# First stage of a hybrid layer: new places in the engines' queues, B rows three pairs ahead, and the product with C rows in two halves

**Profile.** How to read it: one execution, slowest core, us unless ns; L and a number is a source line. 1 busy time by engine, 2 the same in 40 slices (tenths; PEclk the granted TensorE clock), 3 DMA queues, 4 the chain that set the end, 5 groups by cost and what they waited for, 6 DMA issues and landing times. The chain is left out here.

```text
span 476.8 us, 6111 instructions; the slowest of 8 cores (466.9 to 476.8 us)
## 1 busy us (share of the span) xinstructions
PE 373.2 (78%) x2016; PEld 268.6 (56%) x2016; DVE 282.3 (59%) x584; ACT 242.4 (51%) x535; POOL 199.6 (42%) x190
## 2 busy tenths in 40 slices
PE   0955887859566966556579977989999999879996
PEld 0743443526233633223269877955665766779995
DVE  0216547765679466678476654754544488568662
ACT  0364465446455654434124864554654478644553
POOL 2135763593449344665335555632100000053554
PEclk9976786679879987967799987975555699998998
DMA  8401110010101010110011000000000000000000
GB/s 127 167 1 33 34 34 0 0 35 0 33 0 34 1 33 1 33 33 1 0 41 60 2 0 2 0 0 2 1 1 1 1 2 2 1 1 0 1 14 11
DMA packets 4593, 8.87 MB, mean 19 GB/s; under 512 B 457, under 2 KB 1993, under 8 KB 4562
## 3 DMA queue, kind: packets, MB, share of 16 engines
q1 hardware_dynamic: 4562, 8.49, 6.8%
HBM read 8.22 MB, written 0.26 MB: 18 GB/s over the span
## 5 line engine op out<-in xcount | busy, mean ns | idle before, releaser
L560 PE MATMUL bank<-state_c,ident 128*128 128x512 f32 x128 | 90.5, 840 | 42.7 <-DVE state_c L634 42.7
L626 DVE TENSOR_TENSOR_SCAN drive_then_state<-bank,drive_then_state 128x512 f32<-128x512 f32 x64 | 75.4, 1211 | 42.3 <-POOL drive_then_state L616 21.6
L905 POOL TENSOR_TENSOR hidden_lo<-hidden,hidden_hi 128x512 fp32r<-128x512 f32 x44 | 57.0, 1298 | 92.4 <-ACT hidden_hi L884 92.4
L581 ACT ACTIVATE bank<-dt,a_neg 128x255 f32<-128x255 f32 x128 | 55.8, 468 | 40.2 <-DVE drive_then_state L626 39.8
L560 PEld LDWEIGHTS bank<-state_c,ident 128*128 128x128 f32 x128 | 29.1, 248 | 71.1 <-DVE state_c L634 48.3
L537 PE MATMUL bank<-bc_split,row_select 128*128 128x256 f32 x128 | 49.3, 488 | 21.4 <-ACT b_rows L570 21.4
L537 PEld LDWEIGHTS bank<-bc_split,row_select 128*128 128x128 f32 x128 | 27.3, 240 | 48.7 <-ACT b_rows L570 24.6
L821 PE MATMUL bank<-ffn_xT_hi,ffn_w_hi 128*128 128x256 f32 x176 | 53.2, 302 | 0.0
L822 PE MATMUL bank<-ffn_xT_hi,ffn_w_lo 128*128 128x256 f32 x176 | 51.2, 291 | 0.0
L823 PE MATMUL bank<-ffn_xT_lo,ffn_w_hi 128*128 128x256 f32 x176 | 51.1, 290 | 0.0
L884 ACT ACTIVATE hidden_hi<-hidden 128x512 fp32r<-128x512 f32 x44 | 27.8, 632 | 41.4 <-PE bank L840 41.2
(11 more groups left out here) (175 smaller groups left out, 720.9 us busy)
## 6 DMA issues: line engine op xcount, KB each, us to landing
ffn_w_raw<-in_wffn SPq DMA_DIRECT2D x11, 384.0 KB, 3.2
w_in_taps<-in_taps SPq DMA_DIRECT2D x2, 512.0 KB, 9.0
w_in<-in_win SPq DMA_DIRECT2D x2, 256.0 KB, 7.4
probs<-in_wqk SPq DMA_DIRECT2D x1, 512.0 KB, 3.7
row_params<-in_rows SPq DMA_DIRECT2D x1, 396.0 KB
stream<-in_x SPq DMA_DIRECT2D x2, 128.0 KB, 5.3
w_out<-in_wout SPq DMA_DIRECT2D x1, 256.0 KB
probs<-in_rel SPq DMA_DIRECT2D x1, 256.0 KB, 3.7
```

The costliest lines, as they stand in the source:

```text
L560: m = e.matmul(Y[:], ident[:], hc[:, g % 2, i, :], start=(j == 0 and i == 0), stop=(j == PAIRS - 1 and i == 1))
L581: m = e.activation(DECAY[q % 3][:, hh * C + 1:(hh + 1) * C], dt[:, k % 2, hh, 1:], ACT.Exp, scale=aneg[:, n:n + 1])
L626: e.tensor_tensor_scan(row_, DECAY[q % 3][:], row_, 0.0, ALU.mult, ALU.add).then_inc(scan_done, 1)
L905: e.tensor_tensor(hl[:, g % 2, :], hf[:, g % 3, :], f32(hh_[:, g % 2, :]), ALU.subtract).then_inc(lo_done, 1)
```

**Starting point.**

| | us |
|---|---|
| median of the runs | 476.36 (475.65 to 484.25) |
| the profiled execution: its own time | 478.62 |
| span of its slowest core | 476.8 |
| spans of the 8 cores | 466.9 to 476.8 |
| busy in the whole span: TensorE / VectorE / ScalarE / GpSimd | 373.2 / 282.3 / 242.4 / 199.6 |
| busy in 40 to 236 us: TensorE / VectorE / ScalarE / GpSimd | 135.0 / 127.9 / 97.6 / 111.8 |
| mean granted clock of TensorE in 40 to 236 us | 0.80 of full |

**Task.**

```python
u = silu(conv)                                   # (tokens, 256), z is gated later
dt, Bm, Cm = split(u @ xp_w.T, [8, 24])          # 16 columns each of B and C
dt = softplus(dt @ dt_w.T + dt_b)
A = -exp(A_log)                                  # (256, 16)
def step(h, inp):
    dt_t, B_t, C_t, u_t = inp
    h = exp(dt_t[:, :, None] * A) * h + (dt_t * u_t)[:, :, None] * B_t[:, None, :]
    return (h, einsum('bdn,bn->bd', h, C_t))
...
y = ys + u * Dskip
y = y * silu(z)
return y @ out_w.T                               # then layer norm, + residual
```

**Patch.** The spread of C rows for a pair goes ahead of the sum of the pair before; B rows get four buffers and are spread and copied three pairs ahead throughout; the product with the C rows is two instructions, one a state row, each with a semaphore; and side steps move to other places. The diff, with the places of the first stage cut to units 0 and 1 for GpSimd and unit 1 for ScalarE, TensorE and VectorE:

```diff
     "pe": {
...
-        ("m", 1): ((0.5, "pe_out", 0), (2.5, "pe_xT", 2), (3, "pe_conv", 2, 0), (3.5, "pe_conv", 2, 1),
-                   (4, "pe_z", 2), (4.5, "pe_xp", 2), (5, "pe_dt", 2),),
+        ("m", 1): ((0, "pe_out", 0), (2, "pe_xT", 2), (3, "pe_conv", 2, 0), (3, "pe_conv", 2, 1), (3, "pe_z", 2),
+                   (4, "pe_xp", 2), (4.5, "pe_dt", 2),),
...
     "act": {
...
-        ("m", 1): ((1.25, "act_split", 3), (2.5, "act_xT", 2), (4.25, "act_silu", 2), (5, "act_bc", 2),
-                   (5.25, "act_softplus", 2), (6.25, "act_split", 4),),
+        ("m", 1): ((1.25, "act_split", 3), (2.5, "act_xT", 2), (4.25, "act_silu", 2), (4.5, "act_bc", 2),
+                   (5.25, "act_softplus", 2), (6.25, "act_split", 4), (7.25, "act_split", 5),),
...
     "dve": {
...
-        ("m", 1): ((0.5, "dve_yg", 0), (1.25, "dve_post", 0), (2, "dve_stream", 0), (5.25, "dve_bc", 2),
+        ("m", 1): ((0.25, "dve_yg", 0), (1, "dve_post", 0), (2.25, "dve_stream", 0), (5, "dve_bc", 2),
                    (6, "dve_dt", 2),),
...
     "pool": {
...
-        ("m", 0): ((0.5, "pool_ln_in", 1), (0.5, "pool_lo_split", 0), (1.5, "pool_residual", 0),
-                   (1.5, "pool_lo_split", 1), (2.5, "pool_tap_weights", 1), (3.5, "pool_lo_split", 2),
-                   (6.5, "pool_a0", 1), (7.5, "pool_dtu", 1),),
-        ("m", 1): ((1.5, "pool_post", 0), (1.5, "pool_lo_split", 3), (3.5, "pool_residual", 1),
-                   (6.5, "pool_lo_split", 4), (7.5, "pool_dtu", 2),),
+        ("m", 0): ((0.5, "pool_residual", 0), (1.5, "pool_ln_in", 1), (2.5, "pool_lo_split", 0),
+                   (3.5, "pool_tap_weights", 1), (3.5, "pool_lo_split", 1), (7.5, "pool_a0", 1),
+                   (7.5, "pool_dtu", 1),),
+        ("m", 1): ((0.5, "pool_residual", 1), (0.5, "pool_lo_split", 2), (2.5, "pool_post", 0),
+                   (3.5, "pool_lo_split", 3), (7.5, "pool_dtu", 2),),
...
@@ -317,7 +317,7 @@
             first_decay, carried = sbm("first_decay", [P, NS, H]), sbm("carried", [P, 2, 2, H])
             w_taps = sbm("w_in_taps", [P, L, KC, DI])
             hc = sbm("state_c", [P, 2, 2, H * C])
-            bsb = sbm("b_rows", [P, 2, 2, C])
+            bsb = sbm("b_rows", [P, 4, 2, C])
             u, sz = sbm("u", [P, 2, H, C]), sbm("silu_z", [P, 2, H * C])
             dt, dtu = sbm("dt", [P, 2, H, C]), sbm("dtu", [P, 2, H, C])
             t1 = sbm("softplus", [P, H * C])
@@ -370,8 +370,8 @@
...
-        a0_done, first_decay_done, carry_done, mult_done, drive_done, scan_done, cmul_done, nsum_done = (sem(n) for n in (
-            "a0_product_done", "first_decay_done", "carry_done", "drive_product_done", "drive_done", "scan_done", "cmul_done", "nsum_done"))
+        a0_done, first_decay_done, carry_done, mult_done, drive_done, scan_done, cmul_first, cmul_done, nsum_done = (sem(n) for n in (
+            "a0_product_done", "first_decay_done", "carry_done", "drive_product_done", "drive_done", "scan_done", "cmul_first_done", "cmul_done", "nsum_done"))
...
@@ -553,10 +553,10 @@
         def pe_nsum(e, g):
 
             k, j = divmod(g, PAIRS)
-            e.wait_ge(cmul_done, g + 1)
             if j == 0:
                 wait(e, yg_done, k)
-            for i in range(2):
+            for i, done in enumerate((cmul_first, cmul_done)):
+                e.wait_ge(done, g + 1)
                 m = e.matmul(Y[:], ident[:], hc[:, g % 2, i, :], start=(j == 0 and i == 0), stop=(j == PAIRS - 1 and i == 1))
                 if j == 0 and i == 0:
                     for hh in range(H):
@@ -566,8 +566,8 @@
 
         def act_copy_b(e, g):
             e.wait_ge(repb_done, g + 1)
-            wait(e, drive_done, g - 1)
-            e.activation(bsb[:, g % 2].rearrange("p n t -> p (n t)"), PB[:], ACT.Copy).then_inc(bcopy_done, 1)
+            wait(e, drive_done, g - 3)
+            e.activation(bsb[:, g % 4].rearrange("p n t -> p (n t)"), PB[:], ACT.Copy).then_inc(bcopy_done, 1)
 
         def act_decay(e, q):
 
@@ -608,7 +608,7 @@
                 e.wait_ge(dtu_done, k + 1)
             e.wait_ge(bcopy_done, g + 1)
             over_n = dtu[:, k % 2].rearrange("p (o h) t -> p o h t", o=1).to_broadcast([P, 2, H, C])
-            over_h = bsb[:, g % 2].rearrange("p n (o t) -> p n o t", o=1).to_broadcast([P, 2, H, C])
+            over_h = bsb[:, g % 4].rearrange("p n (o t) -> p n o t", o=1).to_broadcast([P, 2, H, C])
             if chunk(k):
                 e.wait_ge(carry_done, carries + 1)
                 e.tensor_tensor(pair, over_n, over_h, ALU.mult).then_inc(mult_done, 1)
@@ -630,8 +630,9 @@
             e.wait_ge(repc_done, g + 1)
             e.wait_ge(scan_done, 2 * g + 2)
             wait(e, nsum_done, g - 1)
-            over_h = PC[:].rearrange("p (n o t) -> p n o t", n=2, o=1).to_broadcast([P, 2, H, C])
-            e.tensor_tensor(hc[:, g % 2].rearrange("p n (h t) -> p n h t", h=H), pair, over_h, ALU.mult).then_inc(cmul_done, 1)
+            for i, done in enumerate((cmul_first, cmul_done)):
+                over_h = PC[:, i * C:(i + 1) * C].rearrange("p (o t) -> p o t", o=1).to_broadcast([P, H, C])
+                e.tensor_tensor(hc[:, g % 2, i].rearrange("p (h t) -> p h t", h=H), pair[:, i], over_h, ALU.mult).then_inc(done, 1)
 
 
 
@@ -1273,20 +1274,16 @@
             pe_dt(e, 0)
 
             pe_rep_b(e, 0)
-            pe_rep_c(e, 0)
-            pe_rep_b(e, 1)
             for g in range(UNITS * PAIRS):
                 k, j = divmod(g, PAIRS)
-                if j < PAIRS - 2:
-                    pe_rep_b(e, g + 2)
                 h.run(e, M(k), j - 0.5)
+                pe_rep_c(e, g)
                 if g:
                     pe_nsum(e, g - 1)
-                    pe_rep_c(e, g)
+                for ahead in ((1, 2, 3) if g == 0 else (3,)):
+                    if g + ahead <= LAST_G:
+                        pe_rep_b(e, g + ahead)
                 h.run(e, M(k), j)
-                if j == PAIRS - 1 and g < LAST_G:
-                    pe_rep_b(e, g + 1)
-                    pe_rep_b(e, g + 2)
             pe_nsum(e, LAST_G)
             for ffn in range(2):
                 first, end = FP * CH * ffn, FP * CH * (ffn + 1)
@@ -1320,19 +1317,17 @@
             act_decay(e, 1)
             act_copy_b(e, 1)
             act_decay(e, 2)
+            act_copy_b(e, 2)
 
             for g in range(UNITS * PAIRS):
                 k, j = divmod(g, PAIRS)
-                if j < PAIRS - 2:
-                    act_copy_b(e, g + 2)
                 h.run(e, M(k), j)
                 for q in (2 * g + 3, 2 * g + 4):
                     if q < UNITS * NS:
                         act_decay(e, q)
                     h.run(e, M(k), j + (0.25 if q % 2 else 0.5))
-                if j == PAIRS - 1 and g < LAST_G:
-                    act_copy_b(e, g + 1)
-                    act_copy_b(e, g + 2)
+                if g + 3 <= LAST_G:
+                    act_copy_b(e, g + 3)
             for ffn in range(2):
                 first, end = FP * CH * ffn, FP * CH * (ffn + 1)
                 for g in range(first, end):
```

More of the change, by code:

```diff
@@ L147 @@
         ("f", 0): ((0, "pe_out", 3), (3, "pe_fx", 1), (4, "pe_logits", 1), (6, "pe_ct", 1),),
-        ("m", 0): ((2.5, "pe_xT", 1), (3, "pe_conv", 1, 0), (3.5, "pe_conv", 1, 1), (4, "pe_z", 1),
-                   (4.5, "pe_xp", 1), (5, "pe_dt", 1),),
-        ("m", 1): ((0.5, "pe_out", 0), (2.5, "pe_xT", 2), (3, "pe_conv", 2, 0), (3.5, "pe_conv", 2, 1),
-                   (4, "pe_z", 2), (4.5, "pe_xp", 2), (5, "pe_dt", 2),),
-        ("m", 2): ((0.5, "pe_out", 1), (2.5, "pe_xT", 3), (3, "pe_conv", 3, 0), (3.5, "pe_conv", 3, 1),
-                   (4, "pe_z", 3), (4.5, "pe_xp", 3), (5, "pe_dt", 3),),
-        ("m", 3): ((0.5, "pe_out", 2), (4, "pe_fx", 0), (4.5, "pe_logits", 0), (6, "pe_ct", 0),),
+        ("m", 0): ((2, "pe_xT", 1), (3, "pe_conv", 1, 0), (3, "pe_conv", 1, 1), (3, "pe_z", 1), (4, "pe_xp", 1),
+                   (4.5, "pe_dt", 1),),
+        ("m", 1): ((0, "pe_out", 0), (2, "pe_xT", 2), (3, "pe_conv", 2, 0), (3, "pe_conv", 2, 1), (3, "pe_z", 2),
+                   (4, "pe_xp", 2), (4.5, "pe_dt", 2),),
+        ("m", 2): ((0, "pe_out", 1), (2, "pe_xT", 3), (3, "pe_conv", 3, 0), (3, "pe_conv", 3, 1), (3, "pe_z", 3),
+                   (4, "pe_xp", 3), (4.5, "pe_dt", 3),),
+        ("m", 3): ((0, "pe_out", 2), (4, "pe_fx", 0), (5, "pe_logits", 0), (6, "pe_ct", 0),),
         ("f", 1): ((2, "pe_yt", 0), (4, "pe_ax", 0), (5, "pe_qk", 0, 0), (5, "pe_qk", 0, 1), (7, "pe_qk", 0, 2),
@@ L169 @@
                    (9, "act_bias", 0, 2), (10, "act_bias", 2, 2),),
-        ("m", 0): ((0.25, "act_split", 0), (1.25, "act_split", 1), (2.5, "act_xT", 1), (3.25, "act_split", 2),
-                   (4.25, "act_silu", 1), (5, "act_bc", 1), (5.25, "act_softplus", 1), (7, "act_a0", 1),),
-        ("m", 1): ((1.25, "act_split", 3), (2.5, "act_xT", 2), (4.25, "act_silu", 2), (5, "act_bc", 2),
-                   (5.25, "act_softplus", 2), (6.25, "act_split", 4),),
```

(31 more changed lines are left out.)

**Effect.** The edit saved 8.9% of the run time.

| | before | after |
|---|---|---|
| median of the runs, us | 477.01 | 437.56 (434.14 to 441.26) |
| ratio | | 0.9112, 95% interval 0.9066 to 0.9158 |
| span of the slowest core, us | 476.8 | 432.5 |
| first scan to first feed-forward matmul | 203.15 | 165.85 |
| from there to the first attention score read | 76.65 | 73.15 |

A forecast was written before the change was run, and what follows sets the result against it. The prediction took the order in which queues hand work over, not any engine's work, to set the first stage's pace. Terms of -19, -9 and +5 gave -23 us, less 4 about -19: 457 us, range 443 to 474.

The forecast's parts named there:

- the scans' wait for drives: First stage: VectorE's scans wait 38.2 us for GpSimd's drives; the forecast took about half of it away, 19 us.
- the wait for C: First stage: VectorE's products wait 14.3 us for TensorE's spread of C; moving it ahead of the summing matmuls removes 9.
- the split product: VectorE's product of a pair becomes two of 128x512, adding 149 ns a pair, 4.8 us over 32 pairs.
- waits that reappear elsewhere: An allowance of 4 us for removed waits that come back elsewhere, taken off the 23 us gain.
- The way to slower: TensorE's queue stops at the next unit's B spread in pair 5, up to 12 us at three unit ends: about 500 us.
- the early start of the sum: TensorE's sum could start earlier with the split product; forecast no gain, since the C spread queued before it needs both halves.
- Nothing behind the stage was to change: Everything after the first stage was to stay the same and only begin about 19 us earlier.

**Why the forecast had the direction right and half the size.**

The forecast subtracted separate waits: 19 us for half of the scans' wait for drives and 9 for the wait for C; it added 5 for the split product and 4 for waits that reappear elsewhere. That made 19 us off the kernel. Measured were 39.4 us by the medians, 37.3 of them in the stage.

**The main cause.** The gain is GpSimd's lead over the scans, which the old kernel lost at the low parts of the feed-forward weights. GpSimd's queue is in order: while its next drive stood behind them it waited 31.9 us at low parts whose high parts ScalarE had not written, since the old table asks for a low part only a quarter of a pair behind its high part, and ScalarE works through the next unit's steps and through decays that wait for the scans before it gets there. In the changed kernel a low part stands two and a quarter pairs behind, and none of the 11 was waited for. With only the 22 split entries put back at their old places the changed kernel took 475.05 us against 434.14 and 434.33, all of its gain lost; the stage grew from 165.85 to 205.5 us, GpSimd waited 61.7 us at low parts and the scans 47.8 us for drives instead of 10.6 (both with the 4.0 us before the stage's first scan).

**The step that failed: the size of the term for the drives.** The forecast named this mechanism, but took half of the 38.2 us away. The scans' wait fell to 6.6 us, so the term was 31.6 and not 19. Half was a guess, made because not each wait for a drive could be tied to a split. More of it could have been: between its drives of 110.97 and 127.72 us GpSimd did nothing but write one low part after a wait of 12.01 us, apart from two steps of 0.20 us, and the scans behind it then waited 3.61 and 2.73 us for drives. One stop of GpSimd is paid again by the scans behind it until the lead is rebuilt.

**A second term had the wrong sign.** Nothing reappeared elsewhere on VectorE: its waits for other things than drives and C fell from 14.1 to 10.3 us, where the forecast had 4 us more. In sum VectorE's waits fell by 31.6 (drives), 6.4 (C) and 3.8 (others) and its work grew by about 4, which makes 38 us, against 37.3 measured.

**The forecast also treated the edits as a sum.** They are not. The new places alone took 462.45 us (stage 12.65 us shorter than 203.15), the new order of the loops, with its four buffers of B rows and the split product, alone 473.23 (2.9 shorter), both 437.56 (37.3 shorter): 21.7 us exist only when both are there. A pair of rows passes a drive, a B copy, a C spread and the scans; with the places alone the drives waited 34.8 us for B copies and the products 28.3 us for C, and with the order alone GpSimd still waited 34.8 us at low parts. Each edit uncovers the wait that the other removes. Under the new places the order is worth 24.65 us (190.5 against 165.85). Undoing the B rows alone costs 10.5 of it, undoing the C order alone 6.05 and undoing the split -1.9; the other 10.0 were not taken apart further.

**C ahead of the sum: forecast 9 us, measured 6.** The wait fell from 14.3 to 7.9 us; with the spread put behind the sum it was 19.8 us, the stage 6.05 us longer and the time 443.69 us. The mechanism was right.

**The split product: forecast +5 us, measured about +2.** VectorE is busy 41.1 us with these products against 39.0. The forecast doubled the 684 ns of one instruction, but two in a row begin before the other has ended and take 1.28 us. With one instruction the stage was 1.9 us shorter; the timed runs (431.83 and 433.71 us against 434.14 and 434.33) point the same way and do not settle it. That the early start of the sum would gain nothing agrees with this.

**The extra work that was not forecast.** In the stage VectorE is busy 138.0 us instead of 134.0, of which the split is 2.1. The other 2 or so are small steps that now run beside other GpSimd steps than before. By the medians over the cores, the normalisation of the second chunk (L139) went from 0.6 to 3.0 us and the residual step of the second layer (L684, L685 after) from 0.6 to 2.7; against that, the normalisation before the feed-forward fell from 2.7 to 1.2, and the residual steps of the first layer took 5.5 us before and 5.3 after. One of the latter, VectorE first and then GpSimd, of the kernel after:

```profile
123.19 1.22 DVE L626 TENSOR_TENSOR_SCAN drive_then_state<-bank,drive_then_state 128x512 f32<-128x512 f32 x1
124.33 3.24 DVE L685 SCALAR_TENSOR_TENSOR mamba_stream<-post_normed,ln_out_rstd,mamba_residual 128x128 f32<-128x128 f32 x2
```

```profile
122.54 1.83 POOL L701 TENSOR_TENSOR ffn_w_lo<-ffn_w_raw,ffn_w_hi 128x768 fp32r<-128x768 f32 x1
124.34 2.35 POOL L618 TENSOR_TENSOR drive_then_state<-dtu,b_rows 128x1024 f32<-128x1024 f32 x1
126.65 0.77 POOL L661 TENSOR_TENSOR mamba_residual<-mamba_stream,row_params 128x256 f32<-128x256 f32 x1
```

Two instructions that take 0.35 us each undisturbed took 3.24 together, as long as the drive and the step behind it, while the scan before, under the low part of 122.54, kept its 1.22 us. The scan has one input in SBUF and one in a bank; the residual step has both in SBUF. The Trainium skill states this on the page "SBUF — State Buffer", section "Who interferes with whom": a VectorE instruction with two SBUF inputs contends with a GpSimd instruction that reads SBUF, one with at most one SBUF input, outside its two-port modes, does not. By that rule the rows agree: 3.24 against 1.22 us.

**Nothing behind the stage was to change: 3.5 us did.** The feed-forward behind the stage, up to the first attention score, took 76.65 us before and 73.15 after, the same instructions. Length, then busy time of TensorE, TensorE's weight loads, VectorE, ScalarE and GpSimd, then the granted clock, for about this stretch: the slowest core before, the slowest core after, and the slowest core with the 22 split entries put back:

```profile
234.10:315.50 81.40, 67.91 (x477) 63.39 (x477) 49.34 (x95) 42.18 (x77) 41.44 (x42) 0.90 0.05 15
```

```profile
197.60:272.30 74.70, 63.75 (x478) 60.05 (x478) 47.77 (x97) 42.14 (x77) 41.45 (x42) 0.95 0.06 17
```

```profile
238.20:311.80 73.60, 62.01 (x475) 58.92 (x473) 47.36 (x94) 41.86 (x77) 41.40 (x42) 0.96 0.06 17
```

The clock is the difference: before, from 249 us on, matmuls start 0.21 us apart (the 1.2 GHz level), after, at the same point of the program, 0.12 us (2.4 GHz). Just before, TensorE had idled 3.21 us before and 3.20 us after, so that gap is not what tells them apart. The stretch took 77.4 us at 0.91 in one core of before, 73.2 at 0.95 after, 72.5 at 0.98 with the product in one instruction. What made the clock fall stays open. The page "TensorE: Matmul & The Clock Gate" of the Trainium skill, section "What's actually happening", says that the clock is set by how busy TensorE has been recently. A denser stage is not what gave the 3.5 us back, by two measurements. With the split entries put back the stage was as long (205.5 us) and its clock as low (0.80) as before, and TensorE waited 4.33 us before its last sums and 3.28 us at the same gap, yet the stretch behind had 0.96 and took 73.6 us. And two cores of the old kernel had 0.69 in the stage, 0.96 behind it, and took 74.5 and 74.7 us.

**The way to slower did not appear.** TensorE's queue was to stop at the next unit's B rows in pair 5, for about 500 us in all (three stops of 12 us would have made 517). The changed kernel shows no wait of TensorE for the split B and C rows; with the old places and the new order it waited 2.8 us in all for them.

**What to carry to other kernels.**

In a pipeline over in-order queues, look for an engine that waits before a side step while its next main step could run, and follow the side step's input back through the queue that writes it: if that queue waits for the consumer's own product, the lead is lost each time. Place the producer of a side step far enough ahead of its user, here two and a quarter pairs instead of a quarter, and check this for every side step: 22 table entries at their old places undid the whole gain here, although the new table alone brought only a third of it. When several waits alternate on one loop, do not add their removals: bound the gain by the loop's next limit instead, here VectorE's 128 us of work in 196, which left at most 68 us to win.

**What the runs showed of the hardware.**

A VectorE instruction with two SBUF operands took up to 2.5 us instead of 0.35 when a GpSimd product ran beside it, and a normalisation step with one SBUF tensor and two values per partition up to 1.85 us instead of 0.34. Scans with one operand in a bank did not lengthen (1211 ns on average before, 1210 after). What this cost went up by only some 2 us with the change, since the old kernel had such overlaps too.

The granted clock of TensorE in a stage that was not touched differed between kernels, 0.92 before and 0.95 after, and that was worth 3.5 us. It did not follow the clock or the length of the stage before: behind a stage of 205.5 us at 0.80 it was 0.96.
